# Recurrence: GpSimd adds scaled value pieces in pairs, and TensorE sums one result in place of two

### What is the reference?

```python
def rec_step(carry, inp):
    R, h = carry
    zt, kt, vt, bt = inp
    qh = jax.nn.softmax(h, axis=-1)
    v_old = jnp.einsum('bhij,bhj->bhi', R, kt)
    R = R + (bt * (vt - v_old))[..., :, None] * kt[..., None, :]
    h = zt + jnp.einsum('bhij,bhj->bhi', R, qh)
    return ((R, h), h)
_, hs = jax.lax.scan(rec_step, (R0, h0), (z, rk, rv, rbeta))
```

### Which lines change?

Of the pieces that POOL scales in a step, it adds two and two into the first one's buffer, with a wait on its own two products before the addition; PE sums the added pair once over the rows. The plan's entries are now an engine and the pieces of one sum, its sort counts 3.5 for a pair, and an entry of POOL that would be the last one has the first of DVE moved behind it. Since pieces are numbered in the order of the plan, the halves of the plan hold other entries than before (d: a piece by DVE, p: a piece by POOL, W: a pair by POOL, and the comma parts the halves):

| pieces | before | after |
|---|---|---|
| 3 | dd, p | dp, d |
| 4 | dd, pd | dd, pd |
| 5 | ddp, dd | ddp, dd |
| 6 | ddp, ddp | ddd, Wd |
| 7 | ddpd, dpd | ddd, dWd |
| 8 | ddpd, dpdp | dddd, Wpd |
| 9 | ddpdd, pddp | dddd, dWpd |
| 10 | ddpdd, pddpd | ddddd, Wdpd |
| 11 | ddpddp, ddpdp | ddddd, WdWd |
| 12 | ddpddp, ddpddp | ddddd, WddWd |
| 13 | ddpddpd, dpddpd | dddddW, dddWd |
| 14 | ddpddpd, dpddpdp | dddddW, dddWpd |
| 15 | ddpddpdd, pddpddp | dddddWd, dddWpd |
| 16 | ddpddpdd, pddpddpp | dddddWd, dddWWd |

```diff
@@ -972,19 +973,37 @@
 
     def plan(n):
 
+
         pieces = -(-n // 4)
         shared = int(pieces * 0.38)
-        done = [((k + 1) * 0.62, "dve") for k in range(pieces - shared)]
-        done += [((k + 1) * 1.25 + 0.3, "pool") for k in range(shared)]
-        return [e for _, e in sorted(done)]
+        parts = [1] * shared if shared < 2 else [2] * (shared // 2) + [1] * (shared % 2)
+        done = [((k + 1) * 0.62, "dve", 1) for k in range(pieces - shared)]
+        at = 0.3
+        for w in parts:
+            at += 1.25 if w == 1 else 3.5
+            done.append((at, "pool", w))
+        done.sort()
+        if done[-1][1] == "pool":
+            done.append(done.pop([e for _, e, _ in done].index("dve")))
+        ends = list(itertools.accumulate(w for _, _, w in done))
+        return [(e, range(end - w, end)) for (_, e, w), end in zip(done, ends)]
     plans = [plan(t + 1) for t in range(N)]
+    engines = [[e for e, _ in p] for p in plans]
     halves = [-(-len(p) // 2) for p in plans]
 
     def before(t, engine):
-        return sum(p.count(engine) for p in plans[:t])
+        return sum(e.count(engine) for e in engines[:t])
+
+    def added(t):
+        return sum(len(ms) == 2 for p in plans[:t] for _, ms in p)
+
+    def held(t, m):
+
+        return 1 + [m - SLOTS in ms for _, ms in plans[t]].index(True)
     EACH = sum(len(p) for p in plans)
     DVES, POOLS = before(N, "dve"), before(N, "pool")
-    COEFS = sum("pool" in p for p in plans)
+    COEFS = sum("pool" in e for e in engines)
+    ADDS = added(N)
 
     with ExitStack() as c:
         def sb(name, shape, dt=F32):
...
@@ -1108,17 +1128,18 @@
                     ins.then_inc(s_d[g], 1)
 
                 def mix(t, g, part):
-                    order = plans[t]
-                    for m in range(0, halves[t]) if part == 0 else range(halves[t], len(order)):
-                        done = 1 + order[:m].count(order[m])
-                        if order[m] == "dve":
+                    order = engines[t]
+                    for j in range(0, halves[t]) if part == 0 else range(halves[t], len(order)):
+                        m = plans[t][j][1][0]
+                        done = 1 + order[:j].count(order[j])
+                        if order[j] == "dve":
                             pe.wait_ge(s_yd[g], p * DVES + before(t, "dve") + done)
                         else:
                             pe.wait_ge(s_yp[g], p * POOLS + before(t, "pool") + done)
                         for q in range(4):
                             ins = pe.matmul(ac[g][32 * q:32 * q + 32, 0:2 * D], fold4[:, rows_of(t + 1, m) // 32 - 1, :],
                                             yp[g][m % SLOTS][:, 2 * D * q:2 * D * q + 2 * D],
-                                            start=(m == 0), stop=(m == len(order) - 1))
+                                            start=(j == 0), stop=(j == len(order) - 1))
                         ins.then_inc(s_ys[g], 1)
 
                 for k, (t, g) in enumerate(slots):
...
@@ -1182,19 +1203,20 @@
                                       ).then_inc(s_max[g], 1)
 
                 def multiply(t, g, part):
-                    order = plans[t]
-                    for m in range(0, halves[t]) if part == 0 else range(halves[t], len(order)):
-                        if order[m] != "dve":
+                    order = engines[t]
+                    for j in range(0, halves[t]) if part == 0 else range(halves[t], len(order)):
+                        if order[j] != "dve":
                             continue
+                        m = plans[t][j][1][0]
                         if t == 0:
                             dve.wait_ge(s_y0, p * 256 + 256)
                         if t == 16:
                             dve.wait_ge(s_y1, p * 256 + 256)
                         dve.wait_ge(s_d[g], p * N + t + 1)
                         if "pool" in order:
-                            dve.wait_ge(s_coef[g], p * COEFS + sum("pool" in o for o in plans[:t]) + 1)
+                            dve.wait_ge(s_coef[g], p * COEFS + sum("pool" in o for o in engines[:t]) + 1)
                         if m >= SLOTS:
-                            dve.wait_ge(s_ys[g], p * EACH + sum(len(o) for o in plans[:t]) + m - SLOTS + 1)
+                            dve.wait_ge(s_ys[g], p * EACH + sum(len(o) for o in plans[:t]) + held(t, m))
                         rows = slice(0, rows_of(t + 1, m))
                         dve.tensor_tensor(yp[g][m % SLOTS][rows, :].rearrange("p (q r d) -> p q r d", q=4, r=2),
                                           ys[rows, :, m, 2 * g:2 * g + 2, :],
...
@@ -1246,23 +1268,30 @@
             with pool.Fori(0, NPASS) as p:
                 copied = 0
                 for t, g in slots:
-                    order = plans[t]
+                    order = engines[t]
                     if "pool" not in order:
                         continue
                     if t == 16:
                         pool.wait_ge(s_y1, p * 256 + 256)
-                    for m, engine in enumerate(order):
+                    pairs = 0
+                    for engine, ms in plans[t]:
                         if engine != "pool":
                             continue
-                        pool.wait_ge(s_coef[g], p * COEFS + sum("pool" in o for o in plans[:t]) + 1)
-                        if m >= SLOTS:
-                            pool.wait_ge(s_ys[g], p * EACH + sum(len(o) for o in plans[:t]) + m - SLOTS + 1)
-                        rows = slice(0, rows_of(t + 1, m))
-                        scale = coef[g][rows, :].rearrange("p (q r m) -> p q r m", q=4, r=2)[:, :, :, m]
-                        pool.tensor_tensor(yp[g][m % SLOTS][rows, :].rearrange("p (q r d) -> p q r d", q=4, r=2),
-                                           ys[rows, :, m, 2 * g:2 * g + 2, :],
-                                           scale[:, :, :, None].broadcast_to([rows.stop, 4, 2, D]), ALU.mult
-                                           ).then_inc(s_yp[g], 1)
+                        pool.wait_ge(s_coef[g], p * COEFS + sum("pool" in o for o in engines[:t]) + 1)
+                        for m in ms:
+                            if m >= SLOTS:
+                                pool.wait_ge(s_ys[g], p * EACH + sum(len(o) for o in plans[:t]) + held(t, m))
+                            rows = slice(0, rows_of(t + 1, m))
+                            scale = coef[g][rows, :].rearrange("p (q r m) -> p q r m", q=4, r=2)[:, :, :, m]
+                            ins = pool.tensor_tensor(yp[g][m % SLOTS][rows, :].rearrange("p (q r d) -> p q r d", q=4, r=2),
+                                                     ys[rows, :, m, 2 * g:2 * g + 2, :],
+                                                     scale[:, :, :, None].broadcast_to([rows.stop, 4, 2, D]), ALU.mult)
+                            ins.then_inc(s_yp[g] if len(ms) == 1 else s_pm[g], 1)
+                        if len(ms) == 2:
+                            pairs += 1
+                            pool.wait_ge(s_pm[g], p * (2 * ADDS) + 2 * (added(t) + pairs))
+                            one, two = (yp[g][m % SLOTS][:, :] for m in ms)
+                            pool.tensor_tensor(one, one, two, ALU.add).then_inc(s_yp[g], 1)
 
 
 def finish(nc, v):
```

More of the change, by code:

```diff
@@ L18 @@
 from contextlib import ExitStack
+import itertools
 F32 = mybir.dt.float32
@@ L1016, in recurrence @@
         s_set, s_end, s_apart, s_mask = sem("rec_set"), sem("pass_ended"), sem("waited"), sem("masks_set")
+        s_pm = [sem(f"pair_made{g}") for g in groups]
         s_k, s_y0, s_y1 = sem("k_loaded"), sem("y_first"), sem("y_rest")
@@ L1154, in _ @@
                                        .rearrange("p (r q x) -> p r q x", r=2, q=4), ACT.Copy).then_inc(s_qs[g], 1)
-                    if "pool" in plans[t]:
+                    if "pool" in engines[t]:
                         act.wait_ge(s_d[g], p * N + t + 1)
```

### Where does the old version spend its time?

One profiled execution on the slowest core, in us unless ns is written; L12 is line 12 of the kernel. 1 busy time (PEld: TensorE's weight loads), 2 busy tenths in 40 slices (PEclk: granted clock), 3 DMA queues, 4 the chain that ended last, 5 costly groups with the idle time before them and its releaser, 6 DMA issues. The chain is left out here.

```text
span 5261.3 us, 143183 instructions
## 1 busy us (share of the span) xinstructions
PE 3161.1 (60%) x54865; PEld 2221.7 (42%) x54865; DVE 3262.3 (62%) x9566; ACT 1663.5 (32%) x4213; POOL 1253.4 (24%) x1261
## 2 busy tenths in 40 slices
PE   3215665556655566555645667777746677778672
PEld 1103454445444444444443444444424444444361
DVE  4656667666676666766643566666634566676566
ACT  2214444444444445444432222111112221111131
POOL 3331111111111111111110133334411233444300
PEclk6656777777776777777775789999965899998995
DMA  1000011100111001110024000000050000000131
GB/s 30 12 5 14 24 28 26 26 23 24 28 26 26 23 24 28 26 26 23 24 94 90 22 20 18 16 14 14 12 146 24 20 20 16 14 16 12 51 114 31
DMA packets 130380, 161.74 MB, mean 31 GB/s; under 512 B 17536, under 2 KB 94032, under 8 KB 128688
## 3 DMA queue, kind: packets, MB, share of 16 engines
q1 hardware_dynamic: 129712, 152.41, 10.7%
HBM read 76.92 MB, written 75.43 MB: 29 GB/s over the span
## 5 line engine op out<-in xcount | busy, mean ns | idle before, releaser
L1262 POOL TENSOR_TENSOR yprod<-ys,coef 128x512 f32<-128x512 f32 (+2 forms) x704 | 724.2, 1057 | 1491.3 <-ACT coef L1157 1491.3
L1119 PE MATMUL hsum<-yprod,fold 128*32 128x128 f32 x17408 | 742.9, 294 | 391.9 <-DVE yprod L1199 391.9
L1199 DVE TENSOR_TENSOR yprod<-ys,dots 128x512 f32<-128x512 f32 (+3 forms) x1472 | 900.8, 679 | 56.1 <-ACT coef L1157 26.5
L555 PE MATMUL bank<-rhs,xexp 64*64 64x64 f32 x8192 | 398.3, 283 | 636.0 <-ACT xexp L740 400.3
L1095 PE MATMUL xdots<-ks,qstat 128*32 128x8 f32 (+31 forms) x8192 | 610.3, 452 | 261.3 <-ACT qstat L1153 227.1
L1119 PEld LDWEIGHTS hsum<-yprod,fold 128*32 128x32 f32 x17408 | 458.3, 115 | 686.8 <-DVE yprod L1199 620.2
L555 PEld LDWEIGHTS bank<-rhs,xexp 64*64 64x64 f32 x8192 | 385.9, 196 | 652.8 <-issue 652.8
L1229 DVE TENSOR_TENSOR xmask<-xdots,own 128x8 f32<-128x8 f32 (+56 forms) x512 | 219.5, 429 | 671.2 <-PE xdots L1095 669.8
L1095 PEld LDWEIGHTS xdots<-ks,qstat 128*32 128x32 f32 x8192 | 257.6, 133 | 510.0 <-ACT qstat L1153 264.1
L713 POOL COPY xexp<-xT 32x512 f32<-32x512 f32 x128 | 132.6, 1036 | 1270.3 <-DVE xT L920 1264.7
L1153 ACT ACTIVATE qstat<-dots 64x128 f32<-64x128 f32 x512 | 197.0, 385 | 689.2 <-PE dots L1079 682.9
(11 more groups left out here) (197 smaller groups left out, 5052.7 us busy)
## 6 DMA issues: line engine op xcount, KB each, us to landing
k_scr<-rT SPq DMA_DIRECT2D x64, 256.0 KB, 2.0
y_scr<-yf SPq DMA_DIRECT2D x128, 128.0 KB, 2.2
z_scr<-zf SPq DMA_DIRECT2D x128, 128.0 KB, 2.3
ks<-k_scr SPq DMA_DIRECT2D x8, 2048.0 KB, 14.3
zring<-z_scr SPq DMA_DIRECT2D x128, 128.0 KB, 2.1
z_scr<-hring SPq DMA_DIRECT2D x128, 128.0 KB, 1.7
hrows<-z_scr SPq DMA_DIRECT2D x126, 128.0 KB, 2.6
ys<-y_scr SPq DMA_DIRECT2D x32, 384.0 KB, 13.8
```

Of the source, the lines that this page charges most:

```text
L555: ins = pe.matmul(out[rows, :], lhsT[rows, :], rhs_[rows, :], start=True, stop=True)
L1119: ins = pe.matmul(ac[g][32 * q:32 * q + 32, 0:2 * D], fold4[:, rows_of(t + 1, m) // 32 - 1, :], yp[g][m % SLOTS][:, 2 * D * q:2 * D * q + ...
L1199: dve.tensor_tensor(yp[g][m % SLOTS][rows, :].rearrange("p (q r d) -> p q r d", q=4, r=2), ys[rows, :, m, 2 * g:2 * g + 2, :], dots_of(g)[ ...
L1262: pool.tensor_tensor(yp[g][m % SLOTS][rows, :].rearrange("p (q r d) -> p q r d", q=4, r=2), ys[rows, :, m, 2 * g:2 * g + 2, :], scale[:, : ...
```

### What were the times without the change?

| | before |
|---|---|
| median time, us (3 runs) | 5256.32 (5247.85 to 5257.25) |
| the profiled execution: its own time, us | 5263.07 |
| the profiled execution: span of the trace, us | 5261.3 |
| granted TensorE clock, mean of the span | 0.769 |
| PE busy, us (share) | 3161.1 (60%) |
| DVE busy, us (share) | 3262.3 (62%) |
| ACT busy, us (share) | 1663.5 (32%) |
| POOL busy, us (share) | 1253.4 (24%) |

### Faster or slower?

Run time went up by 3.8%.

| | after | before, beside it |
|---|---|---|
| median time, us | 5450.93 (5447.40 to 5459.39, 4 runs) | 5252.09 (4 runs) |
| ratio, 95% interval | 1.0381 [1.0363, 1.0399] | |
| profiled execution: its own time, us | 5459.39 | 5263.07 |
| profiled execution: span, us | 5457.7 | 5261.3 |
| granted TensorE clock, mean of the span | 0.735 | 0.769 |

The kernel lost 199 us where 28 had been forecast. First the profile's page of the changed kernel: busy times with shares of the span, the granted clock in 40 slices of the span, and four groups of instructions (count, then busy us and mean ns of one, then idle time before them).

The account below looks back on a forecast made before the run. The prediction took the recurrence's chain of slots as the bound. Waits less saved sums, 16 x (5 x 0.4 - 0.6), gave plus 22 us, and the clock plus 6 us: 5284 us, range 5248 to 5330.

Parts of the forecast that it names:

- The turn: First half of a slot's sums: with 6, 8, 10, 11 and 12 pieces it waits for one VectorE product more, plus 0.61 us.
- A saved sum: Sums over rows on PE: each one less saves 0.24 us in the second half, where it is on the path.
- The sum of waits and savings: Recurrence, 16 slots per piece count: 16 x (5 x 0.4 - 0.6), plus 22 us in all.
- 0.4 was forecast: Slots with 6, 8, 10, 11 and 12 pieces: plus 0.61 us wait, less about 0.2 for one sum fewer behind.
- nothing was forecast: Slots with 13 and 14 pieces: the pair replaces the fifth product, plus 0.25 less 0.24 us.
- gains of 0.15 and 0.35 us: Slots with 15 and 16 pieces: a sum or two saved, minus 0.15 and 0.35 us.
- Less PE work may also cost clock: TensorE's granted clock: may fall with less PE work, since it was 0.50 and 0.90 in two stretches; plus 6 us.
- The way to a faster end: First half's products don't hold the turn, only the second half's ten saved sums count: 5218 us; chance of faster 0.11.

### Why was the prediction wrong?

The main cause of the 199 us is TensorE's clock. In the first half of each slot's sums PE waits for VectorE, which delivers a product every 0.6 us, and a sum takes 0.24 us when sums follow one another. Before the change GpSimd's single pieces put further sums between VectorE's: with eight pieces, three sums followed one another without a pause. The change moves those out of the first half, first into a later pair and then, by the new order, behind the halving. With 6 to 12 pieces PE is left with single sums and a gap after each, and the granted clock in the slots with 6 to 16 pieces fell from 0.93 to 0.82, by estimate about 430 us more at 1.2 GHz in place of 2.4. PE's work on the path then takes longer: the untouched cross products took 751.0 us in place of 610.3.

That the clock is the cause was shown from both sides. With the gaps of the changed kernel filled by sums whose results are not used, the clock was granted in full and the time fell from 5450.93 to 5211.28 us, all waits left in place. With nothing but GpSimd's sums moved out of the first half of the kernel before (5 to 12 pieces), its clock fell to 0.88 and its time rose by 111 us; the untouched cross products alone took 84 us more. The kernel before with its gaps filled took 5189.53 us, at a clock of 0.99; beside it, the changed kernel with filled gaps shows what the change costs without the clock: 22 to 29 us. Which property of the gaps moves the clock, their number or their length, the runs don't separate.

Point by point:

- The turn (PE turning the exponentials) waits for VectorE's third product at eight pieces, and after the change for a fourth: right. The wait from the copied coefficients to the turn grew from 2.39 to 2.92 us.
- A saved sum is worth 0.24 us in the second half: about right, 0.22 us each in the two kernels with filled gaps. Added up from their timelines over the slots with 6 to 16 pieces, the second half (from the end of the cross products to the gathering) took 31 us less (138 for 169), and the stretch from the gathering to the turn 59 us more (665 for 605).
- The sum of waits and savings, plus 22 us: right in size, 22 to 29 us between the kernels with filled gaps, about 10 us of which are the extra sums' own time, but partly by luck, as its errors cancel. At 8 and 10 pieces a slot lost 0.41 us where 0.4 was forecast. At 11 and 12 pieces, with the same forecast, it lost 0.16, since the first half no longer ends on a sum of GpSimd's. At 13 and 14 pieces it lost 0.22 us where nothing was forecast: GpSimd's addition takes 1.27 us, not the 1.03 of its products, and the first half ends on the late pair (up to 0.1 us of the 0.22 is the extra sums'). At 15 and 16 pieces gains of 0.15 and 0.35 us were forecast, and the kernels with filled gaps show losses of 0.05 and 0.17. The extra sums make 0.27 us of each, so gains of about 0.2 and 0.1 us remain; at 16 pieces the third pair comes late, and the second half's 48 matmuls took 1.71 to 1.93 us where they took 1.49 at 15.
- "Less PE work may also cost clock ... I add 6 us": this step failed. The direction was seen; the term came to about 170 to 177 us (199 less 22 to 29, and some 10 us more without the extra sums' own time), nearly thirty times as much. The 6 us stood beside the mean clocks of two stretches and PE's busy share there, and no sum gives them. The busy share says little: it is 75% in the slots with 6 to 16 pieces before and after the change, because slow matmuls fill the time. And the total of PE's work was the wrong quantity: with the pairs summed by PE itself, as many matmuls as before in the new order, the clock stayed at 0.84 and the kernel took 5487.29 us. What moved the clock in these runs was whether sums filled the gaps between the products that PE waits for.
- The way to a faster end, 5218 us, in which "the first half's products don't hold the turn": they did hold it. With the first half of the changed kernel cut back to as many of VectorE's products as before (6 to 14 pieces), 41 us came back (5410.01 us), the clock staying at 0.83.

The Trainium skill, "TensorE: Matmul & The Clock Gate", section "What's actually happening", says that "the default state is throttled, and activity releases the throttle". The runs agree: more matmuls in the same gaps took the granted clock from 0.82 to 1.00. The Trainium skill, same title, section "A second HAM failure mode: psum-queue depth-cycling", tells of an engine that idles shortly between groups of matmuls, often enough for its clock to swing between the two levels. The changed kernel's trace shows that picture: gaps of 0.17 us between the single sums of the first half, and neighbouring slots whose cross products took 1.93 and 3.62 us.

### What carries over to other kernels?

In this kernel PE is on the path and waits in short steps for another engine, and the small jobs that it did in between held its clock up: taking them away saved nothing there and slowed what PE did afterwards. Look for this wherever PE waits in such steps. Read the granted clock stretch by stretch and the mean time of an untouched group of matmuls before and after a change, not the busy share. If the clock is down in such a stretch, unneeded matmuls in the gaps are a cheap test, and here they paid by themselves: 1.3% on the kernel before.

### What did the runs show of the hardware?

- Extra matmuls made a kernel faster: 5632 more of them, in the gaps in which PE waits, took 240 us off the changed kernel, and PE's busy time in the slots with 6 to 16 pieces fell from 1392 to 1254 us.
- The clock reacts to the place of a few sums: one or two sums of 0.24 us per slot with up to 12 pieces, moved behind the cross products of the next slot, took it from 0.93 and 0.94 to 0.89 and 0.88 over some 1780 us.
- GpSimd's addition of two stored products (128x512, float32) took 1.27 us, its multiplication by a broadcast coefficient, of the same size, 1.06 us.
